# Attention with experts on one core: the rotation's products go from ScalarE and GpSimd to VectorE, two low halves go from VectorE to GpSimd

## The chip, the core and the metric

The kernel runs on one core of a Trainium2 chip. TensorE multiplies matrices into PSUM, VectorE, ScalarE and GpSimd work element by element, and DMA engines move data. VectorE and ScalarE read PSUM here, GpSimd only SBUF. The engines run their own instruction streams and wait for each other by semaphores. The metric is the time of one execution on the device in microseconds; lower is better.

## What is computed

A layer norm, then self-attention with rotary positions and a distance bias, and beside it a mixture of experts with one expert per token; both are added to the input. The batch is 8 x 512 tokens of width 256; there are 16 heads of 64.

```python
qkv = (x @ qkv_w.T).reshape(Bb, Ss, 3, H, D)
...
q = _rope(q, c, s)          # [t1*c - t2*s, t1*s + t2*c]
k = _rope(k, c, s)
scores = jnp.einsum('bhqd,bhkd->bhqk', q, k) * SCALE
kb = -p * jnp.log1p(a * dist)
attn = jax.nn.softmax(scores + kb[None], axis=-1)
out = jnp.einsum('bhqk,bhkd->bhqd', attn, v)
...
x = x + attention(xn) + experts(xn)
```

## The kernel before

Products are made in float16 from a high and a low half of each operand (value rounded to float16, and what is left), as three matmuls: high x high, high x low, low x high. Much work of VectorE, ScalarE and GpSimd is making these halves.

Three stages follow each other: the preparation and the experts take the first 330 us or so, attention the rest. The change lies in attention. Its unit is the **quad**: 128 queries of four heads against 512 keys. Four quads make a **group** (four heads of one batch element), four groups a batch element, so there are 8 x 4 x 4 = 128 quads, n = 0 to 127. Each engine runs its own hand-written order, `quad(n, b, q)`:

- TensorE: the scores of quad n (24 matmuls into `ps_s`), the transposes of two of the four heads of quad n-1 (into `ps_t`), a fill, the values of quad n-2 (`values`, first the pair that TensorE turned, then the pair that a DMA turned), another fill.
- A **fill** is a projection into the one PSUM bank `ps_x`. Of the eight in a group four are q and k (`qk` 0 and 1: the two halves of q; 2 and 3: those of k), two are v, two are the output projection y. They work two groups ahead (`ahead`). TensorE may start a fill only when the one before it was read (`x_free`).
- VectorE: `negate` scans a head's scores, adds the bias and makes the row's extreme, four times; then `prob_low`, the low half of the two heads that the DMA turns; `pair_low`, the low half of the two that TensorE turned; every second quad `read_context` (the sums' reciprocals, and the context out of PSUM) and `context_lo`. It also reads v fills' low halves and y fills.
- ScalarE: `turned_high`, four exponentials (each sums its row), `prob_high`, the fills' copies, `context_hi`. It copies all q and k fills to SBUF (`read_qk`).
- GpSimd: `rotate` makes the rotation of a half of q and k in SBUF with six 128x512 instructions per q or k, `high` and `low` its halves; `gather` and `combine` bring the experts' rows and add them.
- SP issues the DMA transposes: `turn_probs` when `prob_low` is done, `turn_context` when `context_lo` is.

Two buffers of `prob_parts` and `pt_dma` are in turn, and `prob` has three: `negate` of quad n waits for `prob_low` of quad n-2. A group's scores wait until the parts of q and k stand, which were made two groups earlier.

## Time and profile before

| | us |
|---|---|
| median of 3 runs | 1339.98 |
| the runs | 1336.64 to 1350.61 |
| the profiled execution | 1345.42 |
| its span, first to last instruction | 1343.4 |
| busy in the span: VectorE, TensorE, ScalarE, GpSimd | 1161.2, 1112.4, 979.8, 898.0 |

Busy time is the union of an engine's instructions. Neighbouring ones can overlap by a little, so a sum of means is more than the busy time. A busy TensorE is not one at its peak, since ends of matmuls are modelled. The idle time before an instruction is put down to whatever released it last. The mean granted TensorE clock was 0.947 of the full one over the span. In the rows below, PE is TensorE, PEld its weight loads, DVE VectorE, ACT ScalarE, POOL GpSimd; L1189 is line 1189 of the kernel. A timeline row has the start and the duration in us, the engine, the line, the operation, out<-in with sizes, and in brackets the idle time before it and what ended it. A row by stretch has, after the stretch and its length, the busy us of PE, PEld, DVE, ACT and POOL with their instruction counts, the granted clock, the DMA share and GB/s.

### The profile page before, as it was taken

The page shows a single profiled execution, that of the slowest core. Times are in us where ns is not written, and L with a number is a line of the kernel's source. Part 1 is how long each engine was busy: PE and PEld are TensorE (multiplying, and loading weights), DVE is VectorE, ACT ScalarE, POOL GpSimd, SP SyncE. Part 2 cuts the span into 40 slices and gives each one's busy share as a digit, 9 for nine tenths or more (in the row PEclk, how much of TensorE's full clock was granted, in tenths as well). Part 3 has the DMA queues.
Part 4 walks back from the last instruction along what each step waited for, and adds up shares of the span by engine and source line. Part 5 has one row for each costly group of instructions (what it writes and reads, how often), then busy time and mean ns, then how long its engine had stood idle before and what let it go on. Part 6 is the DMA issues. An engine that isn't in the chain of part 4 may idle for free.

```text
span 1343.4 us, 35412 instructions
## 1 busy us (share of the span) xinstructions
PE 1112.4 (83%) x14436; PEld 806.8 (60%) x14436; DVE 1161.2 (86%) x2166; ACT 979.8 (73%) x1831; POOL 898.0 (67%) x628
## 2 busy tenths in 40 slices
PE   5730999997488998899889888988998988899884
PEld 5730788884256666566556655665666656566563
DVE  7892899993379999999899988998999999799994
ACT  2793688882288788788778777886888788688782
POOL 3046000001599999999789888988989989798700
PEclk9975899998899999999899999999999999899987
DMA  7633676651036445554554564574446446454453
GB/s 249 252 111 137 224 235 233 237 202 40 0 62 129 99 100 118 114 91 92 119 104 96 112 118 97 102 135 92 92 106 129 100 95 120 107 92 95 108 110 83
DMA packets 390289, 165.79 MB, mean 123 GB/s; under 512 B 340722, under 2 KB 380671, under 8 KB 390128
## 3 DMA queue, kind: packets, MB, share of 16 engines
q1 hardware_dynamic: 377856, 143.26, 44.8%
q0 software_dynamic: 4352, 12.41, 3.2%
q10 hardware_dynamic: 7920, 7.87, 2.2%
q8 instruction: 114, 1.87, 0.6%
q14 instruction: 47, 0.39, 0.1%
HBM read 58.79 MB, written 21.00 MB: 59 GB/s over the span
## 4 chain that ended last, share of the span: by engine, by line
DVE 32%; PE 23%; DMA 14%; issue 4%; ACT 2%; POOL 1%; SPq 0%; DVEq 0%; POOLq 0%
DMA pt_dma<-prob_parts 12%; DVE prob L1177 11%; DVE prob_parts L1189 10%; PE ps_s L1312 5%; PE ps_x L1268 4%; PE ps_x L1278 4%; PE ps_o L1343 4%; DVE pt_pe L1183 4%; PE ps_t L1323 3%; DVE ctx_parts L1204 2%; DVE yacc L1157 2%; PE ps_x L1287 2%; DVE val_lo L1146 2%; DMA ot<-ctx_parts 1%; ACT val_hi L1051 1%
## 5 line engine op out<-in xcount | busy, mean ns | idle before, releaser
L1177 DVE CUSTOM_DVE_ANT_0 prob<-ps_s,strips,score_scale 128x512 f32<-128x512 f32 x512 | 359.0, 743 | 36.4 <-PE ps_s L1312 35.5
L1085 ACT ACTIVATE prob<-prob,neg_max 128x512 f32<-128x512 f32 x512 | 362.9, 713 | 1.7 <-DVE neg_max L1177 1.7
L1189 DVE SCALAR_TENSOR_TENSOR prob_parts<-prob,prob_parts 128x1024 f16<-128x1024 f32 x128 | 208.6, 1629 | 0.0
L1073 ACT ACTIVATE pt_pe<-ps_t 128x1024 f16<-128x1024 f32 x128 | 130.9, 1022 | 97.4 <-PE ps_t L1323 96.9
L1312 PE MATMUL ps_s<-parts 32*128 32x512 f16 x3072 | 197.2, 384 | 1.0 <-DVE neg_max L1177 0.9
L982 POOL TENSOR_TENSOR rot<-rot,prod 128x512 f32<-128x512 f32 x124 | 174.4, 1407 | 9.7
L1268 PE MATMUL ps_x<-xcur,wqkv_hi 128*128 128x512 f16 x512 | 155.2, 385 | 25.7 <-ACT proj L1047 12.3
L1323 PE MATMUL ps_t<-ident,prob 128*128 128x128 f32 x1024 | 140.7, 281 | 40.6 <-DVE pt_pe L1183 40.2
L1323 PEld LDWEIGHTS ps_t<-ident,prob 128*128 128x128 f32 x1024 | 110.7, 142 | 99.2 <-DVE pt_pe L1183 75.2
L1343 PE MATMUL ps_o<-val_hi,pt_dma 128*128 128x64 f16 x2048 | 115.3, 196 | 60.0 <-DMA pt_dma<-prob_parts 60.0
L1183 DVE SCALAR_TENSOR_TENSOR pt_pe<-ps_t,pt_pe 128x1024 f16<-128x1024 f32 x128 | 155.0, 1211 | 1.2 <-ACT pt_pe L1073 1.2
L992 POOL TENSOR_TENSOR parts<-rot,parts 128x1024 f16<-128x1024 f32 x62 | 144.8, 2335 | 9.9 <-ACT parts L1068 5.1
L1343 PEld LDWEIGHTS ps_o<-val_hi,pt_dma 128*128 128x128 f16 x2048 | 102.0, 100 | 65.0 <-DMA pt_dma<-prob_parts 58.0
L1079 ACT ACTIVATE prob_parts<-prob 128x1024 f16<-128x1024 f32 x128 | 135.5, 1059 | 3.3 <-DMA pt_dma<-prob_parts 1.9
L978 POOL TENSOR_TENSOR rot<-proj,cos 128x512 f32<-128x512 f32 x62 | 84.9, 1369 | 72.4 <-ACT proj L1047 55.1
L1312 PEld LDWEIGHTS ps_s<-parts 32*128 32x128 f16 x3072 | 70.1, 94 | 104.9 <-issue 40.2
L623 POOL DMA_DIRECT2D expert_dram<-xa x16 | 11.5, 721 | 176.9 <-ACT xa L664 176.9
L1343 PE MATMUL ps_o<-val_hi,pt_pe 128*128 128x64 f16 x2048 | 111.0, 193 | 0.5 <-DVE pt_pe L1183 0.5
L1278 PE MATMUL ps_x<-wqkv_hi,xcur 128*128 128x256 f16 x512 | 102.5, 288 | 8.2 <-DVE val_lo L1146 7.5
L1343 PEld LDWEIGHTS ps_o<-val_hi,pt_pe 128*128 128x128 f16 x2048 | 104.0, 98 | 8.4 <-DVE pt_pe L1183 0.6
L1287 PE MATMUL ps_x<-wout_hi,ot 128*128 128x256 f16 x512 | 100.2, 283 | 8.9 <-DMA ot<-ctx_parts 7.9
L1343 PE MATMUL ps_o<-val_lo,pt_dma 128*128 128x64 f16 x1024 | 107.2, 196 | 0.0
(189 smaller groups left out, 2872.6 us busy)
## 6 DMA issues: line engine op xcount, KB each, us to landing
raw<-in_L_ffn_w_dram SPq DMA_DIRECT2D x32, 1024.0 KB, 7.1
xa<-in_L_attn_x_dram SPq DMA_DIRECT2D x8, 512.0 KB, 7.8
xt_dram<-xth SPq DMA_DIRECT2D x8, 512.0 KB, 5.1
slots_dram<-zeros SPq DMA_DIRECT2D x4, 1024.0 KB, 8.2
xa<-slots_dram SPq DMA_DIRECT2D x16, 256.0 KB, 5.2
expert_dram<-xa POOLq DMA_DIRECT2D x16, 256.0 KB, 6.8
xcur<-xt_dram SPq DMA_DIRECT2D x8, 512.0 KB, 5.2
res<-in_L_attn_x_dram ACTq DMA_DIRECT2D x8, 512.0 KB, 4.8
```

The source lines that it names most:

```text
L982: nc.gpsimd.tensor_tensor(rot[:, half, :], rot[:, half, :], prod[:], op).then_inc(turned_parts, 1)
L992: nc.gpsimd.tensor_tensor(parts[:, F % 3, w, 1], rot[:], parts[:, F % 3, w, 0], ALU.subtract).then_inc(parts_lo, 1)
L1079: nc.scalar.activation(prob_parts[:, n % 2, 0], prob[:, (2 * n + 1) % 3], ACT.Copy, scale=P_SCALE).then_inc(prob_hi, 1)
L1085: nc.scalar.activation(prob[:, s % 3, q, :], prob[:, s % 3, q, :], ACT.Exp, bias=neg_max[:, 2 * (s % 3) + q:2 * (s % 3) + q + 1], scale=-1 ...
L1177: nc.vector.tensor_tensor_reduce(prob[:, s % 3, q, :], ps_s[u][:], strips[:, HG * j + u, start:start + S], score_scale[:, 0:1], 3.0e38, AL ...
L1183: nc.vector.scalar_tensor_tensor(out=pt_pe[:, n % 2, 1].rearrange("p q k c -> p q (k c)"), in0=ps_t[:], scalar=P_SCALE, in1=pt_pe[:, n % 2 ...
L1189: nc.vector.scalar_tensor_tensor(out=prob_parts[:, n % 2, 1], in0=prob[:, (2 * n + 1) % 3], scalar=P_SCALE, in1=prob_parts[:, n % 2, 0], o ...
L1268: last = nc.tensor.matmul(ps_x[:], wt[a][:, kt, c:c + P], xcur[:, x, kt, :], start=(m == 0), stop=(m == 3 * KT - 1))
L1278: last = nc.tensor.matmul(ps_x[:, i * M:(i + 1) * M], xcur[:, x, kt, t:t + P], wt[a][:, kt, c:c + HG * D], start=(m == 0), stop=(m == 3 * ...
L1312: last = nc.tensor.matmul(ps_s[h][:], parts[rows, F % 3, 0, a, f, t * P:(t + 1) * P], parts[rows, F % 3, 1, c, f, :], start=(i == 0), stop ...
L1323: last = nc.tensor.transpose(ps_t[:, q, kt * P:(kt + 1) * P], prob[:, 2 * n % 3, q, kt * P:(kt + 1) * P], ident[:])
L1343: last = nc.tensor.matmul(ps_o[:, c:c + D], pt[:, n % 2, x, q, kt, :], val[a][:, g, kt, u * D:(u + 1) * D], start=(m == 0), stop=(m == 3 * ...
```

## The change

**Rotation.** The q and k fills 0, 1 and 3 of a group are no longer copied by ScalarE. VectorE reads each out of PSUM and multiplies it with two tables at once (`read_q`): the fill is read twice (a broadcast) against 128x1024 of `trig`, which holds -sin, cos and sin. Fill 2 is still copied by ScalarE (`read_k`), and GpSimd multiplies it (`multiply`). A rotation is then one 128x1024 sum on GpSimd. The high half moves from GpSimd to ScalarE (`high`), the low half stays on GpSimd.

**Low halves.** `prob_low` and `context_lo` go from VectorE to GpSimd. The scale by 16384 goes into the exponential: `shift` adds its logarithm to the row extremes of the two heads that the DMA turns, so the low half is a plain subtraction. As the other two heads' sums lack the scale, `read_context` first multiplies them by it.

**Order.** ScalarE reads its fills earlier, and makes the context's high half ahead of the pair's. VectorE reads a quad's first fill ahead of its last scan. GpSimd gets an order of its own for a group (`group`). At the start VectorE makes both products and sums of the first group. The preparation gets one more table (-sin).

The core of the diff:

```diff
-        proj = sb("proj", [P, 2, 2, S])
-        prod = sb("prod", [P, S])
+        proj = sb("proj", [P, S])
+        prods = sb("prods", [P, 4, S])
         rot = sb("rot", [P, 2, S])
-        parts = sb("parts", [P, 3, 2, 2, 2, S], F16)
+        parts = sb("parts", [P, 5, 2, 2, S], F16)
...
-        sums = sb("sums", [P, 2, 8])
+        sums = sb("sums", [P, 2, 2, HG])
+        sums_pe = sb("sums_pe", [P, 2, 2, 2])
...
+            def multiply(F, fills):
+
+                pool.wait_ge(x_free, fills)
+                pool.wait_ge(rotated, 2 * F + 1)
+                nc.gpsimd.tensor_tensor(prods[:, 0:2, :], proj[:].unsqueeze(1).to_broadcast([P, 2, S]), trig[:, 1:3, :],
+                                        ALU.mult).then_inc(multiplied, 1)
+
             def rotate(F, w, fills):
 
-                done = 6 * (2 * F + w)
                 pool.wait_ge(x_free, fills)
-                wait(pool, turned_parts, done)
-                wait(pool, parts_lo, 2 * F + w)
-                for half, (first, second, op) in enumerate(((cos, sin, ALU.subtract), (sin, cos, ALU.add))):
-                    nc.gpsimd.tensor_tensor(rot[:, half, :], proj[:, w, 0, :], first[:], ALU.mult).then_inc(turned_parts, 1)
-                    wait(pool, turned_parts, done + 3 * half)
-                    nc.gpsimd.tensor_tensor(prod[:], proj[:, w, 1, :], second[:], ALU.mult).then_inc(turned_parts, 1)
-                    pool.wait_ge(turned_parts, done + 3 * half + 2)
-                    nc.gpsimd.tensor_tensor(rot[:, half, :], rot[:, half, :], prod[:], op).then_inc(turned_parts, 1)
-
-            def high(F, w):
-                done = 6 * (2 * F + w)
-                pool.wait_ge(turned_parts, done + 6)
-                wait(pool, scored, 16 * (F - 2))
-                nc.gpsimd.tensor_copy(parts[:, F % 3, w, 0], rot[:]).then_inc(parts_hi, 1)
+                if w:
+                    pool.wait_ge(multiplied, F)
+                pool.wait_ge(parts_lo, 2 * F + w)
+                nc.gpsimd.tensor_tensor(rot[:], prods[:, 0:2, :], prods[:, 2:4, :], ALU.add).then_inc(rotated, 1)
 
             def low(F, w):
                 pool.wait_ge(parts_hi, 2 * F + w + 1)
-                nc.gpsimd.tensor_tensor(parts[:, F % 3, w, 1], rot[:], parts[:, F % 3, w, 0], ALU.subtract).then_inc(parts_lo, 1)
+                nc.gpsimd.tensor_tensor(parts[:, (2 * F + w) % 5, 1], rot[:], parts[:, (2 * F + w) % 5, 0], ALU.subtract).then_inc(parts_lo, 1)
+
+            def prob_low(n):
+                if n < 0:
+                    return
+                pool.wait_ge(prob_hi, n + 1)
+                nc.gpsimd.tensor_tensor(prob_parts[:, n % 2, 1], prob[:, (2 * n + 1) % 3], prob_parts[:, n % 2, 0],
+                                        ALU.subtract).then_inc(prob_lo, 1)
+
+            def context_lo(unit):
...
+                nc.gpsimd.tensor_tensor(ctx_parts[:, 1, two].rearrange("p t c -> p (t c)"), ctxt[:],
+                                        ctx_parts[:, 0, two].rearrange("p t c -> p (t c)"), ALU.subtract).then_inc(ctx_lo, 1)
...
+            def group(b, j):
+                g = NG * b + j
+                F = ahead(b, j)
+                prob_low(4 * g)
+                if b == 0 and j == 0:
+                    combine(0, 1)
+                if b < NB - 1 and j:
+                    if j > 1:
+                        combine(b + 1, j - 2)
+                    if j < 3:
+                        gather(b + 1, j - 1)
+                if F:
+                    rotate(F, 0, fills_before(b, 8 * j) + 2)
+                context_lo(2 * g - 1)
+                prob_low(4 * g + 1)
+                if F:
+                    multiply(F, fills_before(b, 8 * j) + 5)
+                if F:
+                    low(F, 0)
+                prob_low(4 * g + 2)
+                if F:
+                    rotate(F, 1, fills_before(b, 8 * j) + 6)
+                prob_low(4 * g + 3)
+                if F:
+                    low(F, 1)
+                context_lo(2 * g)
...
+            def high(F, w):
+                act.wait_ge(rotated, 2 * F + w + 1)
+                wait(act, scored, 16 * (F - 2 + w))
+                source = prods0[w][:, 0:2, :] if F == 0 else rot[:]
+                nc.scalar.copy(parts[:, (2 * F + w) % 5, 0], source).then_inc(parts_hi, 1)
...
-                nc.scalar.activation(prob_parts[:, n % 2, 0], prob[:, (2 * n + 1) % 3], ACT.Copy, scale=P_SCALE).then_inc(prob_hi, 1)
+                nc.scalar.copy(prob_parts[:, n % 2, 0], prob[:, (2 * n + 1) % 3]).then_inc(prob_hi, 1)
...
+                if u < 2:
+                    act.wait_ge(negated, 4 * n + u + 1)
+                    total = sums_pe[:, n // 2 % 2, n % 2, u:u + 1]
+                else:
+                    act.wait_ge(shifted, n + 1)
+                    total = sums[:, n // 2 % 2, n % 2, u:u + 1]
...
             def quad(n, b, q):
+                read_fill(b, 2 * q)
                 if n:
                     turned_high(n - 1)
-                read_fill(b, 2 * q)
                 exponentials(n, 0)
                 exponentials(n, 1)
                 exponentials(n, 2)
+                read_fill(b, 2 * q + 1)
                 exponentials(n, 3)
-                read_fill(b, 2 * q + 1)
-                prob_high(n)
                 if n % 2 and n >= 3:
                     context_hi(n // 2 - 1)
+                prob_high(n)
+                if n % 2 and ahead(b, q // TPB):
+                    high(ahead(b, q // TPB), n % 4 // 2)
...
+            def read_q(F, i, to):
+
+                if F >= 2:
+                    dve.wait_ge(rotated, 2 * F + i // 2)
+                half = i % 2
+                table = (trig[:, 1:3, :], trig[:, 0:2, :])[half]
+                nc.vector.tensor_tensor(to[:, 2 * half:2 * half + 2, :], ps_x[:].unsqueeze(1).to_broadcast([P, 2, S]), table,
+                                        ALU.mult).then_inc(x_free, 1)
...
+            def shift(n):
+
+                dve.wait_ge(negated, 4 * n + 4)
+                i = 2 * ((2 * n + 1) % 3)
+                nc.vector.tensor_scalar(neg_max[:, i:i + 2], neg_max[:, i:i + 2], LOG_P_SCALE, None, ALU.add).then_inc(shifted, 1)
 
             def read_context(unit):
 
                 dve.wait_ge(pv_done, 4 * unit + 4)
-                nc.vector.reciprocal(rsum[:], sums[:, unit % 2, :]).then_inc(chain, 1)
-                dve.wait_ge(chain, unit + 1)
+                nc.vector.tensor_scalar(sums[:, unit % 2, :, 0:2], sums_pe[:, unit % 2], P_SCALE, None, ALU.mult).then_inc(chain, 1)
+                dve.wait_ge(chain, 2 * unit + 1)
+                nc.vector.reciprocal(rsum[:], sums[:, unit % 2].rearrange("p n u -> p (n u)")).then_inc(chain, 1)
+                dve.wait_ge(chain, 2 * unit + 2)
+                wait(dve, ctx_lo, unit)
...
                 negate(n, j, t, 0)
-                if n % 2 == 0 and n >= 4:
-                    context_lo(n // 2 - 2)
                 negate(n, j, t, 1)
                 negate(n, j, t, 2)
+                read_fill(b, 2 * q)
                 negate(n, j, t, 3)
-                read_fill(b, 2 * q)
-                if n:
-                    prob_low(n - 1)
+                shift(n)
+                if n % 2 and n >= 3:
+                    read_context(n // 2 - 1)
                 if n:
                     pair_low(n - 1)
-                if n % 2 and n >= 3:
-                    read_context(n // 2 - 1)
```

How it moves instructions, at two places. First VectorE in an odd quad, the fourth of a group, where both y fills are read. Before, from the quad's fourth scan on (ISA on 128x512 is a scan, on 128x1 its second half; the second `yacc` opens the next quad):

```order
L1177 ISA prob,neg_max<-ps_s,strips,score_scale 128x512
L1177 ISA neg_max 128x1
L1157 SCALAR_TENSOR_TENSOR yacc<-ps_x,y_scale,yacc 128x512
L1189 SCALAR_TENSOR_TENSOR prob_parts<-prob,prob_parts 128x1024
L1183 SCALAR_TENSOR_TENSOR pt_pe<-ps_t,pt_pe 128x1024
L1195 RECIPROCAL rsum<-sums 128x8
L1197 TENSOR_TENSOR ctxt<-ps_o,rsum 128x512
L1157 SCALAR_TENSOR_TENSOR yacc<-ps_x,y_scale,yacc 128x512
L1177 ISA prob,neg_max<-ps_s,strips,score_scale 128x512
L1177 ISA neg_max 128x1
L1204 SCALAR_TENSOR_TENSOR ctx_parts<-ctxt,ctx_parts 128x512
L1177 ISA prob,neg_max<-ps_s,strips,score_scale 128x512
```

After, from the third scan of the same quad:

```order
L1210 ISA prob,neg_max<-ps_s,strips,score_scale 128x512
L1210 ISA neg_max 128x1
L1187 SCALAR_TENSOR_TENSOR yacc<-ps_x,y_scale,yacc 128x512
L1210 ISA prob,neg_max<-ps_s,strips,score_scale 128x512
L1210 ISA neg_max 128x1
L1224 TENSOR_SCALAR neg_max<-neg_max 128x2
L1229 TENSOR_SCALAR sums<-sums_pe 128x2x2
L1231 RECIPROCAL rsum<-sums 128x8
L1234 TENSOR_TENSOR ctxt<-ps_o,rsum 128x512
L1216 SCALAR_TENSOR_TENSOR pt_pe<-ps_t,pt_pe 128x1024
L1187 SCALAR_TENSOR_TENSOR yacc<-ps_x,y_scale,yacc 128x512
L1210 ISA prob,neg_max<-ps_s,strips,score_scale 128x512
```

The 128x1024 and 128x512 low halves are gone from VectorE, two TENSOR_SCALAR instructions (`shift` and the scaling of sums) stand between the last scan and the context, and the context goes ahead of `pair_low`.

Second GpSimd. Before, this row of eight stands twice in a group, once for q and once for k:

```order
L978 TENSOR_TENSOR rot<-proj,cos 128x512
L980 TENSOR_TENSOR prod<-proj,sin 128x512
L982 TENSOR_TENSOR rot<-rot,prod 128x512
L978 TENSOR_TENSOR rot<-proj,sin 128x512
L980 TENSOR_TENSOR prod<-proj,cos 128x512
L982 TENSOR_TENSOR rot<-rot,prod 128x512
L988 CAST parts<-rot 128x1024
L992 TENSOR_TENSOR parts<-rot,parts 128x1024
```

After, a whole group without gather and combine (where a group has them, up to four more rows stand behind the first):

```order
L999 TENSOR_TENSOR prob_parts<-prob,prob_parts 128x1024
L989 TENSOR_TENSOR rot<-prods 128x1024
L1007 TENSOR_TENSOR ctx_parts<-ctxt,ctx_parts 128x512
L999 TENSOR_TENSOR prob_parts<-prob,prob_parts 128x1024
L980 TENSOR_TENSOR prods<-proj,trig 128x1024
L993 TENSOR_TENSOR parts<-rot,parts 128x1024
L999 TENSOR_TENSOR prob_parts<-prob,prob_parts 128x1024
L989 TENSOR_TENSOR rot<-prods 128x1024
L999 TENSOR_TENSOR prob_parts<-prob,prob_parts 128x1024
L993 TENSOR_TENSOR parts<-rot,parts 128x1024
L1007 TENSOR_TENSOR ctx_parts<-ctxt,ctx_parts 128x512
```

Sixteen instructions became eleven, most of them twice as wide, and the six for `prob_parts` and `ctx_parts` now stand in between those for q and k.

## Rows read from the trace of the kernel before

**Rows 1.** Timeline of VectorE: start us, us, engine, line, operation; quads 16 and 112 begin.
```profile
484.45 0.74 DVE L1177 CUSTOM_DVE_ANT_0 prob<-ps_s,strips,score_scale 128x512 f32<-128x512 f32 x1
...
1210.62 0.74 DVE L1177 CUSTOM_DVE_ANT_0 prob<-ps_s,strips,score_scale 128x512 f32<-128x512 f32 x1
```

**Rows 2.** Busy time by stretch: us, then each engine's busy us and instruction count.
```profile
484.40:1210.55 726.15, 648.56 (x9415) 444.04 (x9415) 676.35 (x1201) 568.62 (x1153) 651.93 (x437) 0.97 0.52 106
```

**Rows 3.** Groups of the same stretch: count, busy us, mean ns, idle before, its releaser.
```profile
L1177 DVE CUSTOM_DVE_ANT_0 prob<-ps_s,strips,score_scale 128x512 f32<-128x512 f32 x384 | 269.4, 742 | 16.8 <-PE ps_s L1312 16.2
L1189 DVE SCALAR_TENSOR_TENSOR prob_parts<-prob,prob_parts 128x1024 f16<-128x1024 f32 x96 | 159.9, 1666 | 0.0
L1183 DVE SCALAR_TENSOR_TENSOR pt_pe<-ps_t,pt_pe 128x1024 f16<-128x1024 f32 x96 | 116.2, 1211 | 0.0
L1204 DVE SCALAR_TENSOR_TENSOR ctx_parts<-ctxt,ctx_parts 128x512 f16<-128x512 f32 x48 | 53.9, 1123 | 0.0
...
L1146 DVE TENSOR_TENSOR val_lo<-ps_x,val_hi 128x512 f16<-128x512 f32 x48 | 33.0, 687 | 18.1 <-ACT val_hi L1051 17.9
```

**Rows 4.** Timeline of TensorE: the scores of two neighbouring quads start.
```profile
801.36 0.61 PE L1312 MATMUL ps_s<-parts 32*128 32x512 f16 x8
...
807.78 0.40 PE L1312 MATMUL ps_s<-parts 32*128 32x512 f16 x4
```

**Rows 5.** Waits in the same stretch: us in total, times, longest us.
```profile
PE ps_o L1343 <- DMA pt_dma<-prob_parts: 43.3, 27, 3.8
```

**Rows 6.** DMA issues, 450 to 1300 us: count, median us to landing.
```profile
pt_dma<-prob_parts SPq DMA_TRANSPOSE x114, 3.7
```

**Rows 7.** Timeline of VectorE: the low half of the PE-turned pair, and what follows.
```profile
808.52 1.21 DVE L1183 SCALAR_TENSOR_TENSOR pt_pe<-ps_t,pt_pe 128x1024 f16<-128x1024 f32 x1
...
809.65 0.73 DVE L1177 CUSTOM_DVE_ANT_0 prob<-ps_s,strips,score_scale 128x512 f32<-128x512 f32 x1
```

**Rows 8.** Timeline of the expert stage, GpSimd and VectorE at the same time.
```profile
174.69 0.71 POOL L623 DMA_DIRECT2D expert_dram<-xa  x1 [10.31 <-ACT xa L664]
...
174.74 0.17 DVE L60 TENSOR_SCALAR expo_e<-expo_e 128x2 int32<-128x2 int32 x1
174.95 0.42 DVE L61 TENSOR_SCALAR expo_e<-expo_e 128x2 int32<-128x2 int32 x1
```

**Rows 9.** Timeline of GpSimd and VectorE in the attention stage.
```profile
652.86 0.69 DVE L1204 SCALAR_TENSOR_TENSOR ctx_parts<-ctxt,ctx_parts 128x512 f16<-128x512 f32 x1
...
800.12 1.27 POOL L982 TENSOR_TENSOR rot<-rot,prod 128x512 f32<-128x512 f32 x1
...
802.57 2.14 POOL L992 TENSOR_TENSOR parts<-rot,parts 128x1024 f16<-128x1024 f32 x1
...
803.56 1.70 DVE L1204 SCALAR_TENSOR_TENSOR ctx_parts<-ctxt,ctx_parts 128x512 f16<-128x512 f32 x1
```

**Rows 10.** One line's instructions: duration min/median/max in ns.
```profile
L1195 DVE RECIPROCAL rsum<-sums x64: 183/186/204, 394.4 to 1328.2; 128x8 f32<-128x8 f32 x64
```

**Rows 11.** Groups of GpSimd in the stretch of rows 2.
```profile
L1000 POOL DMA_INDIRECT got<-expert_dram,source x24 | 29.1, 1213 | 9.2 <-POOL res L1012 4.6 <-issue 3.7 <-POOL parts L992 0.3
L1010 POOL TENSOR_TENSOR got<-got,gate_now 128x512 f32<-128x512 f32 x12 | 21.5, 1794 | 0.0
L1012 POOL TENSOR_TENSOR res<-res,got 128x512 f32<-128x512 f32 x12 | 15.3, 1279 | 0.9
```

**Rows 12.** A group of ScalarE in the same stretch.
```profile
L1047 ACT COPY proj<-ps_x 128x512 f32<-128x512 f32 x96 | 55.3, 576 | 18.8 <-PE ps_x L1268 18.8
```

**Rows 13.** Timeline of ScalarE at the start of attention.
```profile
368.46 1.04 ACT L1068 CAST parts<-rot 128x1024 f16<-128x1024 f32 x1 [10.02 <-POOL rot L982]
...
371.31 0.72 ACT L1085 ACTIVATE prob<-prob,neg_max 128x512 f32<-128x512 f32 x1
```

151 lines of the change are left out of this document (61 added, 90 removed).

## The prediction

> **What bounds the kernel now.** I read the busy shares by stretch first, then the groups of instructions of that stretch, then the waits, and last the instructions in order of time. The change lies in the attention stage, so I took 24 full groups of it, from the row scan of quad 16 at 484.45 us to that of quad 112 at 1210.62 us [rows 1]: 96 quads in 726.2 us, 7.56 us each. In that stretch VectorE is busy 676 us, TensorE 649, GpSimd 652, ScalarE 569 [rows 2]. VectorE is the fullest and has some 50 us left, of which most goes in two waits, 16.8 us for scores and 18.1 us for the high half of a value fill [rows 3]. TensorE does a whole quad in 6.42 us where it is not held (scores start at 801.36 and again at 807.78, [rows 4]), so 96 quads are 616 us of work for it; the rest of its time it waits, 43.3 us of it for the transposing DMA [rows 5], which itself takes 3.7 us at the median [rows 6]. So VectorE sets the pace, and three engines stand close behind it.
>
> **What VectorE loses and gains.** It loses the low half of the DMA-turned pair, 96 times 1.666 us, and the low half of the context, 48 times 1.123 us [rows 3]. Neighbouring instructions overlap by 0.08 us (the 1.21 us pair at 808.52 is followed at 809.65, [rows 7]), so what goes is 96 x 1.586 + 48 x 1.043 = 152 + 50 = 202 us. It gains three products a group, one PSUM input, one SBUF input, 128x1024 out. The nearest row is the low half of the PE-turned pair, which has the same sizes and inputs: 1.13 us from start to start [rows 7]. 72 x 1.13 = 81 us. It also gains a shift of the row maxima (128x2) in every quad and a scaling of four sums in every second one. A 128x2 TENSOR_SCALAR takes 0.17 us where nothing holds it, 0.20 from start to start [rows 8], so 96 x 0.20 + 48 x 0.20 = 29 us. VectorE's own work becomes 676 - 202 + 110 = 584 us, 6.1 us a quad, less than TensorE's 616.
>
> **What the two small instructions may wait.** VectorE and GpSimd get in each other's way over SBUF. At 803.56 the context's low half, which reads two tensors in SBUF, was issued while GpSimd was in a subtraction from 802.57 to 804.71; it took 1.70 us and ended at 805.26. Alone it takes 0.69 us [rows 9], so it began 0.14 us before GpSimd's instruction ended. VectorE's 1.666 us for work of about 1.21 us [rows 3, 7] is the same thing, and it goes away with the two low halves. The new product has one SBUF input, like the pair's low half whose mean is 1.211 us over 96 [rows 3]; I charge it no wait. For the two small ones the rows point two ways. RECIPROCAL on 128x8 never waits: 183 to 204 ns over 64 [rows 10]. But a 128x2 TENSOR_SCALAR in the expert stage did: issued at 174.95 it took 0.42 us in place of 0.17 and ended at 175.37, as GpSimd's DMA issue of 174.69 + 0.71 = 175.40 ended [rows 8]. The shift is the same operation of the same size, so I take that row: it waits for the end of the GpSimd instruction that it meets. By the RECIPROCAL row VectorE would stay at 584 us, by the TENSOR_SCALAR row it goes to 656 or more, as worked out below. The Trainium skill (SBUF — State Buffer, "Who interferes with whom") says that `tensor_scalar` can run in a mode that takes both SBUF ports, one of which is GpSimd's, and then the later of the two is blocked for the other's whole instruction, while an instruction with at most one SBUF input, outside these modes, is not. By that rule the small ones wait and the products do not; the trace agrees as far as these two pairs of rows go, and no run shown here has a small TENSOR_SCALAR against GpSimd's arithmetic.
>
> **GpSimd.** Per group it now makes four low halves of the pair and two of q and k, at the 2.14 us that such a 128x1024 subtraction takes when alone; three 128x1024 products or sums in f32, between 2.14 us and twice the 1.27 us of a 512 one, and I take 2.4; two low halves of the context of 512, taken at 1.15, below the 1.27 [rows 9]. That is 6 x 2.14 + 3 x 2.4 + 2 x 1.15 = 22.3 us. Gather and combine add (29.1 + 21.5 + 15.3) / 24 = 2.7 us [rows 11], and gaps between a dozen instructions 0.8 (an estimate): 25.8 us a group, 6.45 us a quad, 619 us for the 96. Nearly as full as TensorE, but no fuller. In a quad of 7.3 us it is busy 88% of the time. A shift that falls at random into nine instructions of about 2.25 us (and a few short ones) finds on average (9 x 2.11^2 / 2 + 1.8) / 29.2 = 0.75 us ahead of it, the 0.14 us taken off. 96 x 0.75 = 72 us. Behind the waiting shift stand the context, the low half of the PE-turned pair and the next quad's scan on VectorE, and two exponentials on ScalarE.
>
> **The scaling of the sums** follows the shift at once in odd quads. Either it goes before GpSimd's next instruction, and waits nothing, or behind it, up to 1.9 us. No row shows two such in sequence. The bounds are 0 and 48 x 0.88 x 0.85 x 1.9 = 68 us (0.85 for GpSimd's having its next instruction ready, an estimate); I take the middle, 34.
>
> **The sum.** 584 + 72 + 34 = 690 us of VectorE. Of its 50 us of idle I keep 13: the value fill is now read on ScalarE ahead of its other work, and TensorE has room. The stretch becomes 703 us, 0.24 us less a quad, 29 us over the 120 quads with fills. The waits for the DMA are not a term: the low half now starts right behind its high half on ScalarE rather than after a scan on VectorE, so it is issued earlier, except where gather and combine stand ahead of it. ScalarE drops three of four copies of fills, 72 x (0.576 - 0.10), and takes over 48 high halves of about 0.96 us net [rows 12, 13]: 569 - 34 + 46 = 581 us, still hidden. The start of attention gains: before the first exponential at 371.31 ScalarE idled 10.02 us for GpSimd's 12 small multiplications and sums [rows 13], now one product and two sums; VectorE's slower reading of the first fills takes part of it back, so 6 of these 10 us (bounds 0 and 10). In the last 8 quads, without fills, I give 3 us. 29 + 6 + 3 = 38 us: 1345.4 (the profiled execution) becomes 1307. That execution stands 5 us over the median of the runs shown, 1340, so in terms of the median it is **1302 us**.
>
> **Rivals.**
> *The small instructions wait for nothing.* For it: the RECIPROCAL rows [rows 10]. Then VectorE has 584 us and TensorE and GpSimd 616 to 619; with the 50 us of idle that the pace-setter has today, 667 us. 59 us of 96 quads is 74 of 120, and with 9 us from both ends 83: 1262, or 1257 against the median. Against it: the 0.42 us row [rows 8].
> *Both waits in full.* The scaling always loses to GpSimd's next instruction: 584 + 72 + 68 + 13 = 737 us, 14 us more over 120 quads, less 9 at the ends: 1350, or 1345 against the median. VectorE has then exchanged long instructions for waits. For it: GpSimd is nearly always in an instruction. Against it: DVE's queue has the scaling ready before GpSimd's next one starts.
> *GpSimd becomes the bound, and it is slower.* Its order is fixed by hand. In each group the context's low half stands ahead of the second low half of the pair and waits for ScalarE's high half, which waits for VectorE's context, which waits for the values on TensorE; all behind it then comes late, the transposing DMA and the values among it. At today's pace a group has 4 x 7.56 - 25.8 = 4.5 us of room; from there on each forced microsecond of idle counts. At 6.5 us a group a quad takes 8.08 us, 62 us more over 120, less 9: 1398, or 1393. For it: in groups with both gather and combine GpSimd has about 28.6 us of work. Against it: the high half of the context stands ahead of that of the pair on ScalarE, so the wait is a short one. The Trainium skill (GPSIMD Engine Reference, "Engine selection") advises against ordinary two-input arithmetic on GpSimd, about twice VectorE's time. By that rule the moved work is dear, and this rival the likelier; the rows give 2.14 against 1.21 us.
>
> **How the numbers follow.** My forecast, 1285 to 1325, gets 0.42; no waits 0.25; both in full 0.20; GpSimd the bound 0.13. The range goes from 1252 to 1352: it takes in the first three and leaves out the last and the low end of the second. Faster by over 1% means under 1326.6 (1% is about what a measurement of this kernel can tell from no change): the forecast, the second, and a little of the third, 0.68. Within 1%: most of the third and the forecast's upper end, 0.18. Slower: the fourth and a rest, 0.14.
>
> **What would show it.** The 128x2 shift at a mean near 0.9 us, ending as GpSimd's instructions end; if it has 0.17, the first rival. The scaling of the sums near 0.2 or near 2 us decides between forecast and second rival. The product should have 1.21 us without spread; VectorE the fullest, at about 690 us in 96 quads; GpSimd near 620. If GpSimd idles for ScalarE's context more than 4.5 us a group, or TensorE waits for the DMA much longer than now, the last rival has it. I would be wrong from the ground up if a 1024 sum on GpSimd took over 3 us, or if VectorE's product were slowed by GpSimd.

## The result, and the profile after

The changed kernel takes 1376.75 us (median of 10 runs, 1372.51 to 1379.90), the kernel before 1344.11 beside it; the ratio is 1.0239, 95% interval 1.0205 to 1.0273. It is slower by 2.4%, where 1302 us was forecast. Ratios, here and below, compare mean times with those of the kernel before, run beside it, and leave out runs that fell in a slower state of the chip. The profiled execution spans 1376.6 us.

The same 96 quads, from the first scan of quad 16 to that of quad 112. Timeline of VectorE (start us, us, engine, line, operation):

```profile
485.69 0.74 DVE L1210 CUSTOM_DVE_ANT_0 prob<-ps_s,strips,score_scale 128x512 f32<-128x512 f32 x1
...
1243.37 0.74 DVE L1210 CUSTOM_DVE_ANT_0 prob<-ps_s,strips,score_scale 128x512 f32<-128x512 f32 x1
```

757.7 us against 726.2 [rows 1]: the stretch lost 31.5 us, where 23 were to be gained. What lies ahead of it (485.7 against 484.45) and behind it moved by about 1 us, so the loss is in the steady state. Busy time by stretch (us, then TensorE, its weight loads, VectorE, ScalarE, GpSimd, granted clock, DMA share, GB/s):

```profile
485.70:1243.40 757.70, 656.63 (x9411) 454.86 (x9409) 713.98 (x1274) 572.73 (x1129) 577.19 (x312) 0.96 0.55 102
```

VectorE has 714 us where it had 676 [rows 2]; GpSimd has 577, and had 652. VectorE's groups in that stretch (count, busy us, mean ns, idle before and its releaser):

```profile
L1224 DVE TENSOR_SCALAR neg_max<-neg_max 128x2 f32<-128x2 f32 x96 | 152.5, 1588 | 3.3
L1216 DVE SCALAR_TENSOR_TENSOR pt_pe<-ps_t,pt_pe 128x1024 f16<-128x1024 f32 x96 | 116.5, 1214 | 3.4 <-ACT pt_pe L1098 3.4
L1176 DVE TENSOR_TENSOR prods<-ps_x,trig 128x1024 f32<-128x1024 f32 x72 | 87.4, 1214 | 0.7
...
L1229 DVE TENSOR_SCALAR sums<-sums_pe 128x4 f32<-128x4 f32 x48 | 7.6, 158 | 1.2 <-PE ps_o L1372 1.2
```

The shift of the row maxima (L1224), two numbers per partition, takes 1588 ns where 170 are its own. It is now VectorE's second largest group: 152.5 us, almost as much as the low halves of the pair that the change took away (159.9, [rows 3]). The product out of PSUM has 1214 ns, and the scaling of the sums 158. Groups of GpSimd, and waits, in the same stretch (who waited for what: us, times, longest us):

```profile
L999 POOL TENSOR_TENSOR prob_parts<-prob,prob_parts 128x1024 f16<-128x1024 f32 x96 | 205.0, 2136 | 147.5 <-ACT prob_parts L1104 147.5
L989 POOL TENSOR_TENSOR rot<-prods 128x1024 f32<-128x1024 f32 x48 | 113.4, 2362 | 0.3
...
L1007 POOL TENSOR_TENSOR ctx_parts<-ctxt,ctx_parts 128x512 f16<-128x512 f32 x48 | 55.7, 1161 | 17.9 <-ACT ctx_parts L1124 17.9
...
L1026 POOL TENSOR_TENSOR got<-got,gate_now 128x512 f32<-128x512 f32 x12 | 12.5, 1040 | 4.7 <-DMA res<-in_L_attn_x_dram 4.7
```
```profile
ACT prob L1114 <- DVE neg_max L1224: 120.3, 66, 3.7
PE ps_t L1352 <- DVE pt_pe L1216: 83.2, 42, 4.3
...
PE ps_o L1372 <- DMA pt_dma<-prob_parts: 0.3, 1, 0.3
```

The exponentials wait 120 us for the shift and TensorE's transposes 83 us for the low half that is queued behind it. The wait for the transposing DMA is gone (0.3 us, before 43.3 [rows 5]). GpSimd itself waits 147.5 us for ScalarE's high halves: it is not the bound.

The duration of the shift over the whole run (ns, min/median/max), and what it did in one quad. Timeline of GpSimd, then of VectorE, at the same time; an idle time ahead of an instruction stands in brackets:

```profile
L1224 DVE TENSOR_SCALAR neg_max<-neg_max x128: 168/675/8950, 361.7 to 1346.2; 128x2 f32<-128x2 f32 x128
```
```profile
557.02 1.04 POOL L1026 TENSOR_TENSOR got<-got,gate_now 128x512 f32<-128x512 f32 x1 [0.73 <-DMA res<-in_L_attn_x_dram]
...
562.55 2.36 POOL L989 TENSOR_TENSOR rot<-prods 128x1024 f32<-128x1024 f32 x1
564.86 1.15 POOL L1007 TENSOR_TENSOR ctx_parts<-ctxt,ctx_parts 128x512 f16<-128x512 f32 x1
565.97 2.12 POOL L999 TENSOR_TENSOR prob_parts<-prob,prob_parts 128x1024 f16<-128x1024 f32 x1
568.06 2.33 POOL L980 TENSOR_TENSOR prods<-proj,trig 128x1024 f32<-128x1024 f32 x1
570.36 2.11 POOL L993 TENSOR_TENSOR parts<-rot,parts 128x1024 f16<-128x1024 f32 x1
575.21 2.13 POOL L999 TENSOR_TENSOR prob_parts<-prob,prob_parts 128x1024 f16<-128x1024 f32 x1 [2.74 <-ACT prob_parts L1104]
```
```profile
557.37 0.71 DVE L1224 TENSOR_SCALAR neg_max<-neg_max 128x2 f32<-128x2 f32 x1
...
563.55 8.95 DVE L1224 TENSOR_SCALAR neg_max<-neg_max 128x2 f32<-128x2 f32 x1
572.41 1.21 DVE L1216 SCALAR_TENSOR_TENSOR pt_pe<-ps_t,pt_pe 128x1024 f16<-128x1024 f32 x1
```

The shift issued at 557.37 ended at 558.08, as GpSimd's multiplication ended (557.02 + 1.04 = 558.06): that is the wait as forecast. The one issued at 563.55 met the rotation's sum, which ended at 564.91, and did not get in there, nor at the next three ends. It ended at 572.50, as the fifth instruction ended (570.36 + 2.11 = 572.47) and GpSimd had nothing ready. On ScalarE and TensorE that one wait shows as

```profile
572.53 0.72 ACT L1114 ACTIVATE prob<-prob,neg_max 128x512 f32<-128x512 f32 x1 [3.74 <-DVE neg_max L1224]
```
```profile
573.68 0.69 PE L1352 MATMUL ps_t<-ident,prob 128*128 128x128 f32 x2 [4.28 <-DVE pt_pe L1216]
```

In this wait TensorE stood from 569.40 to 573.68 us, and its granted clock fell to 0.50, the lower of its two levels (1.2 GHz). A row by stretch:

```profile
572.20:578.90 6.70, 5.22 (x37) 4.41 (x38) 5.22 (x10) 4.99 (x10) 3.96 (x3) 0.50 0.10 21
```

In the 96 quads the clock was at the lower level for 61 us, in twelve stretches, one after each of their twelve longest shifts; in the kernel before for 38 us, in e6_all_single_columns and e8_no_gather below for 3. What that cost is not measured by itself.

Of the 128 shifts of the trace, 17 met no arithmetic of GpSimd; 98 ended with the GpSimd instruction that they met; 6 sat through two more (about 5.7 us each) and 7 through four more (8.95 us). These 13 stand in the seventh and the eleventh quad of a batch, the third quads of the groups in which GpSimd also gathers, or combines and gathers. There it works off a **backlog**: three or five of its instructions follow each other without a pause. From the starts of the first scans, those quads take about 10.7 and 13.9 us, and the others of a batch 7.3 in the mean, close to the forecast's 703 / 96 = 7.32.

### The profile page after: what moved, and what is told of

It is laid out like the page before. It is cut to its first block, busy times and chain, and to the rows that moved or that the text cites. A ratio compares the mean times of both kernels' runs of the same rounds, so it can differ in the third digit from the quotient of the medians.

```text
span 1376.6 us, 35411 instructions
## 1 busy us (share of the span) xinstructions
PE 1118.5 (81%) x14436; PEld 819.0 (59%) x14436; DVE 1204.0 (87%) x2253; ACT 981.0 (71%) x1795; POOL 822.3 (60%) x481
## 4 chain that ended last, share of the span: by engine, by line
PE 31%; DVE 22%; issue 10%; POOL 6%; DMA 5%; ACT 2%; POOLq 0%; DVEq 0%; SPq 0%; ACTq 0%
PE ps_x L1297 8%; PE ps_t L1352 7%; DVE neg_max L1224 5%; PE ps_x L1316 5%; DVE pt_pe L1216 5%; PE ps_o L1372 5%; DVE prob L1210 4%; PE ps_s L1341 4%; DMA ot<-ctx_parts 3%; PE ps_x L1307 2%; DMA res<-in_L_attn_x_dram 2%; DVE yacc L1187 2%; POOL prob_parts L999 2%; POOL rot L989 2%; DVE val_lo L1167 1%
## 5 line engine op out<-in xcount | busy, mean ns | idle before, releaser
L999 POOL TENSOR_TENSOR prob_parts<-prob,prob_parts 128x1024 f16<-128x1024 f32 x128 | 273.3, 2136 | 199.4 <-ACT prob_parts L1104 199.4
L1352 PE MATMUL ps_t<-ident,prob 128*128 128x128 f32 x1024 | 152.2, 296 | 111.5 <-DVE pt_pe L1216 110.2
L1352 PEld LDWEIGHTS ps_t<-ident,prob 128*128 128x128 f32 x1024 | 119.7, 150 | 170.4 <-DVE pt_pe L1216 158.5
L1224 DVE TENSOR_SCALAR neg_max<-neg_max 128x2 f32<-128x2 f32 x128 | 189.1, 1478 | 4.4
L1216 DVE SCALAR_TENSOR_TENSOR pt_pe<-ps_t,pt_pe 128x1024 f16<-128x1024 f32 x128 | 155.4, 1214 | 7.9 <-ACT pt_pe L1098 7.9
L989 POOL TENSOR_TENSOR rot<-prods 128x1024 f32<-128x1024 f32 x62 | 146.4, 2361 | 12.3 <-DVE parts L1261 11.9
L993 POOL TENSOR_TENSOR parts<-rot,parts 128x1024 f16<-128x1024 f32 x62 | 132.2, 2132 | 6.3 <-ACT parts L1093 6.3
L1104 ACT CAST prob_parts<-prob 128x1024 f16<-128x1024 f32 x128 | 133.7, 1045 | 2.1
L1316 PE MATMUL ps_x<-wout_hi,ot 128*128 128x256 f16 x512 | 110.6, 302 | 11.6 <-DMA ot<-ctx_parts 10.7
L1176 DVE TENSOR_TENSOR prods<-ps_x,trig 128x1024 f32<-128x1024 f32 x93 | 113.0, 1215 | 6.1 <-PE ps_x L1297 5.2
L1372 PE MATMUL ps_o<-val_lo,pt_pe 128*128 128x64 f16 x1024 | 106.7, 195 | 0.0
```

What stands on the lines that cost most here:

```text
L989: nc.gpsimd.tensor_tensor(rot[:], prods[:, 0:2, :], prods[:, 2:4, :], ALU.add).then_inc(rotated, 1)
L999: nc.gpsimd.tensor_tensor(prob_parts[:, n % 2, 1], prob[:, (2 * n + 1) % 3], prob_parts[:, n % 2, 0], ALU.subtract).then_inc(prob_lo, 1)
L1104: nc.scalar.copy(prob_parts[:, n % 2, 0], prob[:, (2 * n + 1) % 3]).then_inc(prob_hi, 1)
L1216: nc.vector.scalar_tensor_tensor(out=pt_pe[:, n % 2, 1].rearrange("p q k c -> p q (k c)"), in0=ps_t[:], scalar=P_SCALE, in1=pt_pe[:, n % 2 ...
L1224: nc.vector.tensor_scalar(neg_max[:, i:i + 2], neg_max[:, i:i + 2], LOG_P_SCALE, None, ALU.add).then_inc(shifted, 1)
L1316: last = nc.tensor.matmul(ps_x[:, i * M:(i + 1) * M], ot[:, x, 2 * k + i, kt, :], wot[a][:, 2 * g + kt, :], start=(m == 0), stop=(m == 5))
```

## The experiments

Two theories stood at the start. **Starved shift**: the small instruction has to wait until GpSimd pauses, and everything behind it waits too. **Full groups**: GpSimd's fixed order in the groups with gathers makes the long quads, and the shift only stands in time that is lost anyway. Of each edit the lines that matter are shown; the semaphore counts that follow from them, and like changes, are left out.

### Without the shift, with the shift elsewhere, and the shift in the kernel before

e1_no_shift (the third and fourth exponentials then wait for their own scans instead of the shift):

```diff
-                nc.vector.tensor_scalar(neg_max[:, i:i + 2], neg_max[:, i:i + 2], LOG_P_SCALE, None, ALU.add).then_inc(shifted, 1)
```

> The changed kernel without the addition of log(16384) to the row maxima of the DMA-turned pair (left out: that pair's probabilities stay unscaled; nothing else is left out). Two theories of the 1376.6 us. Starved shift: the 128x2 addition took 1478 ns in the mean instead of 0.17 because it comes to run only when GpSimd pauses, and VectorE and the exponentials stood behind it; without it the two long quads of a batch (10.7 and 13.9 us) fall to about 7.5, the others from 7.3 to about 6.9, so about 7.0 us per quad and 1265 us in all (1235 to 1300). Full groups: the long quads come of GpSimd's order in the groups that also combine and gather, and the addition only takes up time that would be lost anyway; then the long quads stay near 10 and 13 us and the kernel at 1340 to 1375 us.

Measured: 1328.08 us, 0.9926 (0.9885 to 0.9967) of before. It is 49 us faster than the change, but not at 1265. The seventh and eleventh quads fall to 6.8 and 8.1 us in the mean, but the others rise from 7.3 to 7.5. One line had a mean of 194 ns over the whole run of the changed kernel and now reads (min/median/max ns; then the same line as a group):

```profile
L1222 DVE TENSOR_SCALAR sums<-sums_pe x64: 164/1240/3177, 379.8 to 1308.2; 128x4 f32<-128x4 f32 x64
```
```profile
L1222 DVE TENSOR_SCALAR sums<-sums_pe 128x4 f32<-128x4 f32 x64 | 88.0, 1375 | 13.8 <-PE ps_o L1364 13.7
```

The scaling of the sums has taken over the wait. In the changed kernel it ran right behind the shift, which had just waited for GpSimd, and so it got through at 158 ns. The shift was the first of two in the same queue.

e2_shift_on_act, the same addition on ScalarE:

```diff
+                nc.scalar.add(neg_max[:, i:i + 2], neg_max[:, i:i + 2], LOG_P_SCALE).then_inc(shifted, 1)
```

> The same addition made by ScalarE between the second and the third exponential of a quad, nothing left out. Starved shift: as without the addition, plus one small ScalarE instruction of about 0.2 to 0.25 us per quad and a third exponential that still waits for the fourth scan: 1270 to 1310 us, long quads gone. Full groups: 1340 us or more, long quads still there.

Measured: 1308.90 us, 0.9769 (0.9705 to 0.9833). It is at the edge of what the starved shift expected, and the scaling still waits:

```profile
L1229 DVE TENSOR_SCALAR sums<-sums_pe 128x4 f32<-128x4 f32 x64 | 63.5, 993 | 13.0 <-PE ps_o L1371 12.9
```

That is 24.5 us less than in e1_no_shift, and the kernel is 19 us faster, although ScalarE does one instruction more per quad. Why the scaling waits less here is not shown.

e3_shift_two_columns, on VectorE in single columns (each of the two exponentials then waits for its own addition):

```diff
-                nc.vector.tensor_scalar(neg_max[:, i:i + 2], neg_max[:, i:i + 2], LOG_P_SCALE, None, ALU.add).then_inc(shifted, 1)
+                for u in (2, 3):
+                    dve.wait_ge(negated, 4 * n + u + 1)
+                    i = 2 * ((2 * n + 1) % 3) + u - 2
+                    nc.vector.tensor_scalar(neg_max[:, i:i + 1], neg_max[:, i:i + 1], LOG_P_SCALE, None, ALU.add).then_inc(shifted, 1)
```

> The addition stays on VectorE but as two instructions of 128x1, each waiting for its own scan. The starved-shift theory leaves open whether a 128x1 instruction waits for GpSimd too; RECIPROCAL at 128x8 and the 128x1 reads of the scans' minimum never did. If it waits as the 128x2 does, there are up to two waits per quad and the kernel takes 1375 to 1420 us; if it does not, each takes 0.1 to 0.2 us and the kernel takes 1270 to 1310 us. Full groups: 1340 us or more in either case.

Measured: 1329.96 us, 0.9930 (0.9891 to 0.9969). None of the expected ranges holds it, but the rows decide (min/median/max ns; then a group):

```profile
L1225 DVE TENSOR_SCALAR neg_max<-neg_max x256: 146/153/156, 365.0 to 1305.4; 128x1 f32<-128x1 f32 x128
```
```profile
L1230 DVE TENSOR_SCALAR sums<-sums_pe 128x4 f32<-128x4 f32 x64 | 81.3, 1270 | 8.6 <-PE ps_o L1373 8.5
```

Not one of 256 additions of 128x1 waited. The kernel is as slow as e1_no_shift for the same reason: the 128x4 scaling now waits.

e4_before_small puts one 128x2 addition into the kernel before:

```diff
+                nc.vector.tensor_scalar(spare[:], neg_max[:, i:i + 2], 1.0, None, ALU.add).then_inc(spared, 1)
```

> The kernel before with one more 128x2 addition on VectorE behind the fourth scan of each quad, written to a spare tile that nobody reads. Starved shift: GpSimd is busy 652 of 726 us in this kernel too, so the addition takes 1 to 2 us in the mean where 0.17 is its own time, and the kernel loses 40 to 120 us (1385 to 1465), less where VectorE's idle time takes it up. Full groups: the addition costs its own 0.17 us, at most 22 us over 128 quads: 1340 to 1365 us.

Measured: 1415.70 us, 1.0572 (1.0483 to 1.0660).

```profile
L1225 DVE TENSOR_SCALAR spare<-neg_max x128: 169/261/2921, 369.6 to 1378.9; 128x2 f32<-128x2 f32 x128
```
```profile
L1225 DVE TENSOR_SCALAR spare<-neg_max 128x2 f32<-128x2 f32 x128 | 72.1, 563 | 4.4
```

The mean, 563 ns, is below what I expected, the loss is within it: 75 us, as much as the instruction's whole busy time. VectorE is the bound there [rows 2], so all of it counts. An instruction that does nothing for anybody costs this kernel 5.7%.

### Both small instructions out of GpSimd's way

e5_both_on_act adds to e2_shift_on_act:

```diff
-                nc.vector.tensor_scalar(sums[:, unit % 2, :, 0:2], sums_pe[:, unit % 2], P_SCALE, None, ALU.mult).then_inc(chain, 1)
+                nc.scalar.activation(sums[:, unit % 2, :, 0:2], sums_pe[:, unit % 2], ACT.Copy, scale=P_SCALE).then_inc(scaled, 1)
```

> Both small VectorE instructions go to ScalarE: the addition to the maxima (as in e2_shift_on_act) and the scaling of the sums. Nothing is left out. Taking the addition away made the scaling wait instead (128x4: 1375 ns in e1_no_shift, 993 ns in e2_shift_on_act, 194 ns in the changed kernel). If the wait of small VectorE instructions for GpSimd is the cause, now none is left: about 50 us of waiting fewer than in e2_shift_on_act for some 13 us more of ScalarE, 1260 us (1235 to 1290). If GpSimd's order in the groups that combine and gather makes the quads of 9 to 10 us, they stay and the time stays at 1295 to 1312 us.

Measured: 1267.73 us, 0.9411 (0.9350 to 0.9472). On ScalarE neither waits for GpSimd:

```profile
L1121 ACT ACTIVATE neg_max<-neg_max 128x2 f32<-128x2 f32 x128 | 25.2, 197 | 17.5 <-DVE neg_max L1223 17.5
...
L1126 ACT ACTIVATE sums<-sums_pe 128x4 f32<-128x4 f32 x64 | 13.0, 203 | 0.0
```

e6_all_single_columns adds to e3_shift_two_columns:

```diff
-                nc.vector.tensor_scalar(sums[:, unit % 2, :, 0:2], sums_pe[:, unit % 2], P_SCALE, None, ALU.mult).then_inc(chain, 1)
+                for k in range(2):
+                    for u in range(2):
+                        nc.vector.tensor_scalar(sums[:, unit % 2, k, u:u + 1], sums_pe[:, unit % 2, k, u:u + 1], P_SCALE, None, ALU.mult).then_inc(chain, 1)
```

> Both small instructions stay on VectorE, in single columns: two additions of 128x1 per quad and four scalings of 128x1 per two quads. Nothing is left out. In e3_shift_two_columns the 128x1 additions took 152 ns in the mean and the 128x4 scaling 1270 ns. If a 128x1 instruction does not wait for GpSimd, this kernel loses the scaling's wait (64 x 1.1 us = 70 us) and pays 64 x 3 x 0.15 = 29 us: 1270 to 1300 us, against 1330 us of e3_shift_two_columns. If the 128x1 form was only lucky in its place, the scalings wait instead, and it is 1325 us or more.

Measured: 1261.86 us, 0.9371 (0.9316 to 0.9425), a little below the range expected. The scaling's row, and the busy time of the same 96 quads:

```profile
L1232 DVE TENSOR_SCALAR sums<-sums_pe x256: 142/144/155, 385.1 to 1243.5; 128x1 f32<-128x1 f32 x128
```
```profile
471.60:1134.90 663.30, 633.15 (x9411) 436.50 (x9409) 589.50 (x1514) 568.19 (x1129) 577.72 (x312) 1.00 0.62 116
```

Of the 512 single-column instructions 404 ran wholly inside an arithmetic instruction of GpSimd, and the longest took 155 ns. Both kernels do all the work of the change and are 6% faster than before. In e5_both_on_act the third exponential still waits for the fourth scan, so its earlier release in the runs without the 128x2 shift on VectorE is not what brings the gain. GpSimd does the same 577 us, in the same order as in the changed kernel, so full groups is refuted as the cause of the loss. VectorE falls from 714 to 590 us, and TensorE is now the fullest with 633 of 663.

e11_shift_pair is e6's scaling with the 128x2 shift kept:

```diff
+                for k in range(2):
+                    for u in range(2):
+                        nc.vector.tensor_scalar(sums[:, unit % 2, k, u:u + 1], sums_pe[:, unit % 2, k, u:u + 1], P_SCALE, None, ALU.mult).then_inc(chain, 1)
```

> The changed kernel with the scaling of the sums in single columns and the addition to the maxima left as it is, 128x2. Nothing is left out. In the changed kernel the scaling hardly waited (194 ns), because it runs right behind the addition, which has already waited for GpSimd. So if the addition alone holds VectorE, this is as slow as the changed kernel: 1370 to 1385 us, with additions of 1.4 to 1.5 us in the mean. If the two wait together for more than the addition does, it falls towards 1330 us.

Measured: 1374.83 us, 1.0215 (1.0165 to 1.0264), with

```profile
L1224 DVE TENSOR_SCALAR neg_max<-neg_max x128: 169/512/8791, 364.1 to 1344.8; 128x2 f32<-128x2 f32 x128
```

The shift alone is enough for the whole loss. Each of the two holds VectorE when the other is gone; only without both is the whole gain there.

### Where turns are lost repeatedly

e8_no_gather leaves out, from the second batch on, what GpSimd does for the experts' rows (and the loads that prepare it):

```diff
-                if b < NB - 1 and j:
-                    if j > 1:
-                        combine(b + 1, j - 2)
-                    if j < 3:
-                        gather(b + 1, j - 1)
```

> The changed kernel with GpSimd's gathers and combines left out from the second batch on (the rows of the experts are not added to those batches); the addition to the maxima stays a 128x2 instruction of VectorE. In the changed kernel 13 of the 128 additions lost GpSimd to the next instruction two or four times over (5.6 to 8.95 us each), all in the two quads of a batch that follow a combine or a gather; the others waited 0.7 us. If it is the backlog behind combine and gather that makes GpSimd's instructions follow each other without a pause, no addition takes over 3 us here, their mean falls to 0.7 to 0.9 us, which is what the forecast put, and the time falls by the two long quads, 7 x 9.4 = 66 us, to 1310 us (1295 to 1325). If turns are lost without a backlog too, additions of 4 us and more remain, and the time is 1335 us or more.

Measured: 1309.59 us, 0.9730 (0.9681 to 0.9779). The shift (min/median/max ns; then as a group of the whole run, and of the 96 quads), and the same 96 quads:

```profile
L1218 DVE TENSOR_SCALAR neg_max<-neg_max x128: 170/750/2225, 360.6 to 1276.7; 128x2 f32<-128x2 f32 x128
```
```profile
L1218 DVE TENSOR_SCALAR neg_max<-neg_max 128x2 f32<-128x2 f32 x128 | 134.8, 1053 | 4.4
```
```profile
L1218 DVE TENSOR_SCALAR neg_max<-neg_max 128x2 f32<-128x2 f32 x96 | 103.5, 1078 | 3.3
```
```profile
470.50:1174.00 703.50, 632.59 (x9410) 436.49 (x9409) 666.66 (x1274) 571.68 (x1129) 525.39 (x264) 1.00 0.59 105
```

No shift waited past the end of the GpSimd instruction that it met, none took over 2.3 us, and the 96 quads take 54 us less than in the changed kernel, of which the shift is 152.5 - 103.5 = 49. That the 703.5 us are the forecast's 703 is luck: the forecast had counted gather and combine in, and its terms were 584 + 72 + 34 + 13, where this kernel has 579 of VectorE's own work, 96 x (1.078 - 0.17) = 87 of the shift's waiting, nothing for the scaling and 37 idle. The mean, 1053 ns, is a little above the 0.7 to 0.9 us expected.

e12_order_alone changes only GpSimd's order, in the changed kernel:

```diff
                 prob_low(4 * g)
+                if F:
+                    rotate(F, 0, fills_before(b, 8 * j) + 2)
                 if b == 0 and j == 0:
                     combine(0, 1)
...
-                if F:
-                    rotate(F, 0, fills_before(b, 8 * j) + 2)
```

> The changed kernel with only the order of e9_rotate_first: in each group GpSimd makes the first sum of the rotation ahead of combine and gather; the addition to the maxima and the scaling stay as the change has them, 128x2 and 128x4. Nothing is left out. If additions lose GpSimd repeatedly because the work of combine and gather leaves a backlog of instructions that are ready one behind the other, the backlog is still there, only one instruction of it has moved: some additions still take 4 us or more and the time is 1345 to 1380 us. If it was only this order that lined those instructions up, none takes over 3 us and the time falls to that of e8_no_gather and a few us for the gathers, 1310 to 1325 us.

Measured: 1353.89 us, 1.0106 (1.0035 to 1.0178).

```profile
L1224 DVE TENSOR_SCALAR neg_max<-neg_max x128: 169/800/7636, 361.2 to 1320.3; 128x2 f32<-128x2 f32 x128
```

The seventh quad is now like its neighbours; the eleventh, with combine and gathers, still has a shift of up to 7.64 us in seven batches, and takes 12.6 us. One instruction moved took away the shorter of the two long waits, not the longer one.

### Which small instructions wait

e10_forms puts one small instruction per quad on a spare tile into e6_all_single_columns, a different one in each batch:

```diff
+                if b == 0:
+                    nc.vector.tensor_scalar(o[:, 0:1], a[:, 0:1], 1.0, None, ALU.add).then_inc(spared, 1)
...
+                elif b == 3:
+                    nc.vector.tensor_scalar(o[:, 0:4:2], a[:, 0:4:2], 1.0, None, ALU.add).then_inc(spared, 1)
...
+                elif b == 5:
+                    nc.vector.reciprocal(o[:, 0:8], a[:, 0:8]).then_inc(spared, 1)
```

> The kernel of e6_all_single_columns with one more small VectorE instruction per quad on a spare tile that nobody reads, behind the two additions, in another form in each batch: addition of 128x1 (batch 0), of 128x2 (1), TENSOR_TENSOR of 128x1 with two inputs (2), addition of 128x2 with every second element (3), COPY of 128x2 (4), RECIPROCAL of 128x8 (5), TENSOR_TENSOR of 128x2 (6), addition of 128x3 (7). What waits shows durations that spread up to 2 us, what does not stays at 0.1 to 0.2 us. Expected from the runs so far: no wait in batches 0 and 5, waits in batch 1; an addition of 128x4 with gaps in its output waited, so batch 3 should too; two inputs waited at 1024 elements, so batches 2 and 6 should; 4 and 7 open. Waits only in batches 1 and 7 would mean that the plain addition in full rows is what waits.

Measured (min/median/max ns of 16 each; L1239 is the one with every second element):

```profile
L1233 DVE TENSOR_SCALAR spare<-spare x16: 143/144/145, 361.5 to 463.3; 128x1 f32<-128x1 f32 x16
L1235 DVE TENSOR_SCALAR spare<-spare x16: 158/434/9432, 470.4 to 586.3; 128x2 f32<-128x2 f32 x16
L1237 DVE TENSOR_TENSOR spare<-spare x16: 149/270/10652, 594.8 to 715.9; 128x1 f32<-128x1 f32 x16
L1239 DVE TENSOR_SCALAR spare<-spare x16: 157/236/10599, 725.7 to 836.7; 128x2 f32<-128x2 f32 x16
L1241 DVE COPY spare<-spare x16: 157/440/9458, 845.3 to 965.0; 128x2 f32<-128x2 f32 x16
L1243 DVE RECIPROCAL spare<-spare x16: 192/193/195, 974.9 to 1079.2; 128x8 f32<-128x8 f32 x16
L1245 DVE TENSOR_TENSOR spare<-spare x16: 150/311/10605, 1086.2 to 1203.9; 128x2 f32<-128x2 f32 x16
L1247 DVE TENSOR_SCALAR spare<-spare x16: 157/352/2110, 1212.5 to 1310.9; 128x3 f32<-128x3 f32 x16
```

TENSOR_SCALAR on one column and RECIPROCAL never wait. TENSOR_SCALAR on two or three columns and COPY on two do, with gaps between the elements too, and TENSOR_TENSOR with two inputs in SBUF does even on one column. The longest took 10.65 us, for 128 sums. The last batch has no gathers, and there the longest is 2.1 us. (One execution, 1342.67 us; its time was not what it was for.)

The Trainium skill (VectorE: DVE Perf Modes, "Mode 2×_2P — use both read ports for one tensor") says that `tensor_scalar` and `tensor_copy` out of SBUF can be split in half along the outermost dimension that is not 1, one half for each port. The trace agrees so far: one column, with nothing to split, took 144 ns without spread, two took up to 9.4 us; that the mode is the reason is argued, no run shows the mode itself. The Trainium skill (SBUF — State Buffer, "Who interferes with whom"), which the prediction used, has the two-input TENSOR_TENSOR out of SBUF contend too; L1237 agrees.

### One part alone, and the best version

e7_rotation_alone keeps the products and the new rotation and puts both low halves back on VectorE, in the order that it had before:

```diff
-                shift(n)
...
+                if n:
+                    prob_low(n - 1)
```

> One part of the change alone: the products out of PSUM and the new rotation stay; the low halves of the DMA-turned pair and of the context go back to VectorE as before, so that neither the addition nor the scaling is needed. Nothing is left out. GpSimd loses 2.13 us per quad and 1.15 us per two quads, so it is busy about half of the time, and the low halves on VectorE meet it less often than before (1666 ns before, 1215 alone; expected near 1450). VectorE then has per 96 quads 584 - 72 - 34 + 139 + 43 = 660 us against 676 before: 1290 to 1330 us if the waits on GpSimd are what the time goes by. If it is instead the move of the low halves that pays and the rotation that costs, this is 1345 us or more.

Measured: 1398.47 us, 1.0397 (1.0335 to 1.0460). My expectation had a slip: it took from 584 us the 72 and 34 of waiting that 584 never held. By the prediction's terms it should have read 584 - 29 (the small ones) + 139 + 43 = 737 us of VectorE. Measured over the same 96 quads, and the low half of the pair:

```profile
486.40:1253.90 767.50, 653.72 (x9408) 436.67 (x9408) 745.30 (x1274) 574.01 (x1130) 354.56 (x168) 0.99 0.53 100
```
```profile
L1197 DVE SCALAR_TENSOR_TENSOR prob_parts<-prob,prob_parts 128x1024 f16<-128x1024 f32 x128 | 212.5, 1661 | 0.0
```

VectorE is full with 745 us: it has 81 us of products more and next to nothing less. That the low half still has 1661 ns, with GpSimd busy less than half of the time, I had not expected either; it meets GpSimd in fixed places, above all that of each group's third quad (2597 ns in the mean). So the rotation part is what loads VectorE, the low-half part is what relieves it, and the small instructions, which only the low-half part needs, ate the relief. What ScalarE's new order does by itself no run separates.

e9_rotate_first is e6_all_single_columns with GpSimd's order of e12_order_alone:

```diff
                 prob_low(4 * g)
+                if F:
+                    rotate(F, 0, fills_before(b, 8 * j) + 2)
```

> The kernel of e6_all_single_columns with one thing moved: in each group GpSimd makes the first sum of the rotation ahead of combine and gather, not behind them. In e6_all_single_columns the third quad of the group with both takes 8.7 to 10.1 us where others take 6.1 to 7.3, and there ScalarE stands 2.65 us for that sum (rot) ahead of its high half. If that is the cause, those seven quads come down to about 7 us and the kernel gains 15 to 20 us on its 1262: about 1245 us (1238 to 1255). If the quad is long because GpSimd has too much work in that group, the wait turns up at a later quad and nothing is gained (1255 to 1268).

Measured: 1253.67 us, 0.9339 (0.9289 to 0.9388). ScalarE's high half of the rotated pair, in e6_all_single_columns and in this kernel:

```profile
L1093 ACT CAST parts<-rot 128x1024 f16<-128x1024 f32 x62 | 64.8, 1045 | 20.8 <-POOL rot L989 20.7
```
```profile
L1093 ACT CAST parts<-rot 128x1024 f16<-128x1024 f32 x62 | 64.8, 1045 | 2.3 <-POOL rot L989 2.3
```

The wait for the sum is gone, 20.7 to 2.3 us, but the eleventh quad's gain (7.7 to 10.1 us, now 6.1 to 6.5) is given back in part at the twelfth (6.9 to 8.8, now 7.5 to 10.2). The two kernels' intervals overlap; that e9_rotate_first is the faster one rests on the waits and the spans (1260.2 and 1250.4 us), not on a timed comparison. Either is over 6% faster than the kernel before. Of the 15 to 20 us that the move was to bring, at most 10 show.

## Why the prediction was wrong

**The step that failed** is the price of the shift: "it waits for the end of the GpSimd instruction that it meets", 0.75 us in the mean, 72 us. Measured in the 96 quads: 96 x (1.588 - 0.17) = 136 us. The 84 shifts that did not lose GpSimd twice have 64.4 us together, 0.77 each with their own 0.17, so 0.60 of waiting: for them the law was right and its price high (in e8_no_gather, where all shifts are like that, it was 0.91). The other 12 have 88.1 us. The sum took a mean over GpSimd instructions one by one; what counts is how long GpSimd runs without VectorE getting in, and that was up to five instructions. The prediction held the thought that could have warned: it argued that the scaling might lose to GpSimd's next instruction and gave it up to 1.9 us, but did not ask the same of the shift, nor of losing more than once. And the row that the law was taken from was thin: it was a DMA issue of GpSimd, and the TENSOR_SCALAR of the same size just ahead of it (174.74, 0.17 us, [rows 8]) lay inside that same issue and did not wait.

**The other terms of the 703 us.** VectorE's own work was to be 584 us; measured 714 - 136 = 578. Right. The products at 1.21 us without spread: 1214 ns, right. The scaling was to wait 34 us (0 to 68); it waited none, because the shift ahead of it had. Its price is real, but appears only when the shift is cheap. Idle was to be 13 us; it is 757.7 - 714 = 43.7. The waits for scores and value fills did shrink, but VectorE now waits 19.9 us for y fills out of TensorE, most of it here:

```profile
L1187 DVE SCALAR_TENSOR_TENSOR yacc<-ps_x,y_scale,yacc 128x512 f32<-128x512 f32 x37 | 27.6, 746 | 13.9 <-PE ps_x L1316 13.9
```

Why TensorE is late there is left open. GpSimd was to have 619 us and has 577: its long instructions cost what was put (2.14, 2.36 and 1.16 us), but gathers and combines are cheaper (L1026 has 1040 ns, before 1794 [rows 11]). The likely reason is that VectorE's long two-input instructions no longer stand against them: with these back, in e7_rotation_alone, the second instruction of a combine has 1.82 us, in the changed kernel 1.27. There are also no gaps to add to busy time. 584 + 72 + 34 + 13 = 703; 578 + 136 + 0 + 43.7 = 757.7.

**The start.** 6 us were to be gained. The gain came, and was larger: the first exponential, at 371.31 before [rows 13], starts 12 us earlier.

```profile
359.19 0.72 ACT L1114 ACTIVATE prob<-prob,neg_max 128x512 f32<-128x512 f32 x1
```

But quad 16 starts at 485.7 instead of 484.45: the first batch, in which one quad takes 13.9 us, has used it up.

**The rivals.** That the small ones wait for nothing is what e6_all_single_columns makes true by another form: forecast 1257, measured 1261.86 (the 96 quads 667, measured 663.3). Both waits in full (1345) had the right kind of cause, and stopped at one lost turn for the scaling. GpSimd as the bound (1393) has the right sign and the wrong reason: its price was to come of GpSimd's waiting for the context, which is 17.9 us in 96 quads, 0.7 us a group, far below the 4.5 us from which it was to decide. It did name the groups with gather and combine as the place. The advice of the Trainium skill against arithmetic on GpSimd (GPSIMD Engine Reference, "Engine selection") is not borne out here, though GpSimd is indeed the slower engine (2.13 us for a low half of the pair, VectorE about 1.21): it made 96 of them and was not the bound, and with the small instructions out of the way the whole change is worth 6%, where without its low-half part it costs 4% (e7_rotation_alone).

**The range** ended at 1352 because no case in it let an instruction of 0.17 us wait for more than one GpSimd instruction.

## What to carry to other kernels

When work moves to GpSimd, list every VectorE instruction that shares SBUF with it, the tiny ones first, and price each at the longest run that GpSimd makes without a pause, at the place where VectorE issues it, as an upper bound; a mean over single instructions came near only in the kernel without gathers and combines (0.91 us against 0.75). Try such an instruction in single columns or on ScalarE before judging the move: here it turned 2.4% slower into 6% faster. And when one waiting instruction is taken away, look at the next one in the same queue, since the first may have waited for both.

## What the runs showed of the hardware

- A waiting VectorE instruction ends about 0.03 us after the end of a GpSimd instruction (21 to 71 ns, median 26, over 111 shifts), but not always of the one that it met. At 93 ends where GpSimd's next instruction followed at once, VectorE got in at 53 and lost at 40. The Trainium skill (SBUF — State Buffer, "Who interferes with whom") has the loser blocked for the other's whole instruction; here the measurement goes further, the 8.95 us shift was blocked until the fifth had ended.
- What decides at such an end stays open. The same pair of GpSimd instructions went both ways (L999 followed by L980: VectorE in at 16, lost at 13), others always one way (L993 by L1007: in at 29 of 29; L980 by L993: lost at 13 of 13). That GpSimd's next instruction is ready is not enough for a loss: in e8_no_gather VectorE got in at all 60 ends where the next followed at once. The repeated losses go with gather and combine: without them there was none, and with one instruction moved past them (e12_order_alone) the waits of 5.7 us were gone.
- A TENSOR_SCALAR of 128x1 took 0.14 to 0.16 us whatever GpSimd did (e3, e6), one of 128x2 up to 9.4 us (e10_forms), and two of 128x1 start some 0.06 to 0.12 us apart (e6): the form is worth more than the count.
- ScalarE's versions of the small instructions in e5_both_on_act never waited for GpSimd: 197 ns for the addition and 203 for the scaling in the mean.
